# Products of probabilities and values: two units in a row at every second unit

**Profiler page.** The page is one execution under the profiler, slowest core; times in us unless marked ns, Lnnn a source line. Parts: engine busy times, 40 slices in busy tenths (PEclk is TensorE's granted clock), DMA queues, the critical chain, the costliest instruction groups (busy, mean ns, idle before and its releaser), DMA issues.

```text
span 2551.4 us, 58447 instructions
## 1 busy us (share of the span) xinstructions
PE 2128.6 (83%) x24737; PEld 1221.0 (48%) x24838; DVE 1689.3 (66%) x3766; ACT 1264.4 (50%) x2041; POOL 782.0 (31%) x658
## 2 busy tenths in 40 slices
PE   3558988888797886748889999999999999998963
PEld 1346565655565564424345444454444544444432
DVE  5546474656656454348878788788787888777327
ACT  2414334343424211213676667766677666766713
POOL 2132323414143011144424335243362432412110
PEclk8789989999999988877999999999999999999977
DMA  3201010101011011134414233142331322213063
GB/s 97 66 18 43 26 51 18 62 24 51 18 35 35 18 51 47 37 110 113 117 44 121 72 84 118 41 120 76 85 117 35 117 59 76 76 35 124 12 231 132
DMA packets 131541, 179.28 MB, mean 70 GB/s; under 512 B 9121, under 2 KB 95137, under 8 KB 131281
## 3 DMA queue, kind: packets, MB, share of 16 engines
q1 hardware_dynamic: 129104, 175.02, 22.6%
q10 hardware_dynamic: 2176, 0.52, 0.1%
HBM read 97.40 MB, written 77.59 MB: 69 GB/s over the span
## 4 chain that ended last, share of the span: by engine, by line
PE 63%; DVE 22%; ACT 7%; issue 4%; POOL 2%; DMA 1%; SPq 0%; DVEq 0%; POOLq 0%; ACTq 0%
PE general L893 11%; PE general L579 10%; PE out_of_heads L767 9%; DVE maxima L1443 8%; PE scores L722 6%; PE general L565 4%; PE general L904 4%; PE general L545 3%; PE turned_scores L736 3%; PE out_of_heads L653 3%; PE out_of_heads L663 2%; PE scores L611 2%; PE general L553 2%; PE out_of_heads L787 1%; PE scores L671 1%
## 5 line engine op out<-in xcount | busy, mean ns | idle before, releaser
L1443 DVE TENSOR_REDUCE maxima<-scores 128x1 f32<-128x512 f32 (+3 forms) x1536 | 795.3, 552 | 228.9 <-PE scores L698 117.8
L1092 ACT ACTIVATE probs_turned<-turned_scores 128x512 f32<-128x512 f32 x1152 | 679.6, 601 | 354.7 <-PE turned_scores L698 181.4
L722 PE MATMUL scores<-k_stacks,q_stacks 59*128 59x512 bf16 (+3 forms) x1536 | 444.4, 335 | 59.2 <-DVE maxima L1443 51.6
L736 PE MATMUL turned_scores<-q_stacks,k_stacks 61*128 61x512 bf16 (+3 forms) x1536 | 436.1, 329 | 9.4 <-ACT probs_turned L1092 9.4
L722 PEld LDWEIGHTS scores<-k_stacks,q_stacks 59*128 59x128 bf16 x1536 | 124.1, 94 | 285.8 <-DVE maxima L1443 218.1
L1765 POOL TENSOR_TENSOR ln_low<-ln 128x512 bf16<-128x512 f32 x128 | 138.4, 1088 | 286.6 <-DVE ln L1425 262.6
L1744 POOL TENSOR_SCALAR ln<-x_for_attention,ln_mean_var,ln_rstd 128x256 f32<-128x256 f32 x104 | 127.9, 1239 | 187.9 <-DVEq L1532 96.6
L1680 POOL TENSOR_TENSOR state_low<-state_doubled,state_high 128x2048 bf16<-128x2048 f32 x14 | 57.0, 4068 | 363.0 <-ACT state_high L1025 363.0
L1019 ACT ACTIVATE gate_tanhs<-general,feature_vectors 128x512 f32<-128x512 f32 x96 | 66.0, 687 | 204.4 <-PE general L579 200.2
L1408 DVE TENSOR_SCALAR reciprocals<-scores 128x16 f32<-128x16 f32 x64 | 11.1, 173 | 224.4 <-PE scores L671 224.3
L767 PE MATMUL out_of_heads<-probs_turned,values 128*17 128x512 f32 (+3 forms) x1536 | 154.6, 498 | 0.0
(11 more groups left out here) (252 smaller groups left out, 5347.8 us busy)
## 6 DMA issues: line engine op xcount, KB each, us to landing
x_after_attention<-x_residual SPq DMA_DIRECT2D x16, 1024.0 KB, 5.3
x_times_wo<-x_wo_out SPq DMA_DIRECT2D x64, 256.0 KB, 2.1
q_stacks<-q_stack SPq DMA_DIRECT2D x64, 256.0 KB, 4.7
k_stacks<-k_stack SPq DMA_DIRECT2D x64, 256.0 KB, 4.9
x_for_attention<-in_x SPq DMA_DIRECT2D x8, 1024.0 KB, 5.5
x_residual<-in_x SPq DMA_DIRECT2D x8, 1024.0 KB, 5.4
x_for_attention<-x_after_attention SPq DMA_DIRECT2D x8, 1024.0 KB, 5.5
ffn_h<-x_times_wo SPq DMA_DIRECT2D x32, 256.0 KB, 6.1
```

The lines of the kernel that those rows point to most:

```text
L722: mx = pe.matmul(bank_s[:, first * P:(first + tiles) * P], QS[at_s:at_s + QROWS, r, i * P:(i + 1) * P], KS[at_s:at_s + QROWS, r, k0 * P:(k ...
L736: ex = pe.matmul(bank_t[:, first * P:(first + tiles) * P], KS[at_t:at_t + KROWS, r, j * P:(j + 1) * P], QS[at_t:at_t + KROWS, r, i0 * P:(i ...
L1092: nc.scalar.activation(PR[:, s % SLOTS, :], TB[s % 2][:, :], ACT.Exp).then_inc(sem["ex_taken"], 1)
L1443: r = dve.tensor_reduce(MP[:, gg % 2, g, at:at + 1], max_bank[m][:, first * P:(first + tiles) * P], AX.X, ALU.max)
```

**Old kernel.**

| what | value |
|---|---|
| device time, median of 3 | 2546.62 us |
| span of the profiled execution | 2551.4 us |
| TensorE matmul busy | 2128.6 us (83%) |
| VectorE busy | 1689.3 us (66%) |
| ScalarE busy | 1264.4 us (50%) |
| GpSimd busy | 782.0 us (31%) |
| share of the chain that ended last: TensorE, VectorE, ScalarE | 63%, 22%, 7% |

**Computes.**

```python
scores = jnp.einsum('bthd,bshd->bhts', q, k) / jnp.sqrt(jnp.asarray(HD, x.dtype))
scores = scores + alibi[None]
scores = jnp.where(causal[None, None], -jnp.inf, scores)
attn = jax.nn.softmax(scores, axis=-1)
out = jnp.einsum('bhts,bshd->bthd', attn, v).reshape(Bb, Ss, Dd)
return out @ Wo + bo
...
x = x + _L0_attn_b_ref(_layernorm(x, axis=-1), ...)
x = x + _L0_ffn_ref(_layernorm(x, axis=-1), ...)
```

**Patch.** The products of a unit no longer always follow in the unit after it. Of the nine units of a group, 0 and 1 are multiplied in a row where unit 1 was multiplied alone, and so are 2 and 3, 4 and 5, 6 and 7; unit 8 stays alone at its old place. Units 0, 2, 4 and 6 thus come four steps later than before; the matmuls are the same, and so are the functions of all other engines. The ring of 12 slots keeps its size.

```diff
+            def values_due(s):
+
+                unit = s // HEADS - 1
+                if s % HEADS < HEADS - 1 or not 0 <= unit < STEPS // HEADS:
+                    return ()
+                u = unit % NU
+                return (unit,) if u == NU - 1 else (unit - 1, unit) if u % 2 else ()
...
                 attend(s, b, k)
-                if kk % HEADS == HEADS - 1 and 0 < s // HEADS <= STEPS // HEADS:
-                    values_unit(s // HEADS - 1)
+                for unit in values_due(s):
+                    values_unit(unit)
                 if kk == 27 and group_in(gg + 1):
                     turn_max(gg + 1)
```

**Forecast.** The prediction took TensorE to bound the softmax half. From 2546.6 us it took 27 us for 128 merged bursts and added 9 us for VectorE starving and banks not yet free, giving 2529 us, range 2514 to 2546 us.

**Effect.** Run time went up by 0.8%.

The changed kernel takes 2570.76 us against 2547.89 us before (the median of the three runs named above and a fourth), a ratio of 1.008 with a 95% interval of 1.0063 to 1.0097: 0.8% slower, where 0.7% faster was forecast. One execution of the changed kernel that lasted about twice as long as all others is left out.

The account below looks back on a forecast made before the run.

Parts of the forecast that it names:

- TensorE sets the time, so what it saves shortens the kernel: Softmax half: TensorE busy 193.33 of 200 us, so its savings shorten the time unless VectorE or ScalarE takes them back.
- A merged burst saves a switch, about 0.21 us: Softmax half: nine bursts per group of heads become five, 128 merged in all, each saving about 0.21 us, 27 us together.
- The two parts of 0.11 and 0.1 us: Per merged burst: 0.11 us saved at its end, in the scores behind; an estimated 0.1 us at its start, emptying the array.
- VectorE starves in bursts of 1.85 us, which costs 9 us: VectorE's two banks, 1.1 us of work, bridge bursts of about 1.85 us; it starves up to 0.8 us each; part of 9 us.
- A fourth step with nothing behind its scores meets banks not yet free, and VectorE's slack covers most of it: Even units: TensorE meets unfreed banks; VectorE's slack of 40 us in 200 covers most, within the same 9 us loss.
- The ring of probabilities gives no new wait: Ring slots: no new wait, as a unit's products still end before the exponentials that need its slots.
- The strongest way to the other side: Switches are hidden and each of 128 merged bursts starves VectorE, losing 0.1 us: 2560 us; chance of slower 0.07.

**Why the prediction was wrong.**

The forecast was 2529 us, faster by 0.7%; the measured time is 2570.76 us, slower by 0.8%.

**The main cause.** The change takes the products away from the ends of 128 units, and there they had been the work that covered other engines' time. At a unit's end TensorE has written the last pieces into the two general banks (those for projections, output product and gates) and scores into both banks of each form, and it can go on only when ScalarE and VectorE have taken them out. The starts of the steps in the two traces count this. In a sequence, the 16 steps that lost their burst would be 16.5 us shorter without any wait (1.08 or 0.98 us each); they are 12.4 us shorter, and the first steps of the units behind them, whose pieces want the same banks, are 4.4 us longer. This makes 8.5 us of waits in a sequence, 68 us in all. Against them stand 23 us of saved switches between kinds of matmul, and some 27 us by which other steps are shorter, mostly where TensorE had waited already. What remains, 17 us by the steps, is most of the 20 us that the softmax half is longer in the trace and of the 23 us that the kernel is longer in time. TensorE's lower clock adds some 6 us, an estimate.

A kernel with the products of every second unit done twice, and no place left empty, counts the same by times. It takes 2626.44 us, 77 us more than the kernel before, where the changed kernel takes 23 us more. So 132 us of TensorE's work at the 128 places costs only 54 us. Of the 78 us that do not show, about 12 us are the changed kernel's lower clock, and 66 us fill waits, near the 68 us of the steps. With the takes of the banks cut to half of their columns in both kernels, the loss is 4.6 us (2470.92 and 2475.53 us; 10.4 us in the softmax half of the traces). With the exponentials cut as well it is 1.5 us (2460.28 and 2461.74 us), not told from nothing, and the inner sequences are 0.3 us shorter each in the changed kernel.

**TensorE sets the time, so what it saves shortens the kernel.** This step failed. It rested on averages, 193 of 200 us busy and 17.3 us of waits for maxima in 900 us. They count only the waits that the order before leaves over. (Of VectorE's 166.2 us, 157.6 us stood behind scores.) TensorE was so busy because its work stood where it covered them. In the changed kernel it is busy 189.49 of 200 us.

**A merged burst saves a switch, about 0.21 us.** Right for half of the bursts. A burst taken away gives 1.08 us where nothing waits, a second product in a row adds 0.86 us: 0.22 us for a pair. Where turned outputs stand behind the burst it is 0.12 us. This makes 22 to 23 us for the 128, not 27 us. The two parts of 0.11 and 0.1 us behind and ahead of a burst are not shown: the 0.21 us that the first was measured against is the row of the turned scores, another instruction. The Trainium skill, "TensorEngine Tiling (Array Packing)", section "Key Properties", states that changing the tiling mode drains TensorE. The 0.22 us agree with that, as the products use column groups and the scores half arrays, but no run here separates this change from the one between float32 and bfloat16.

**VectorE starves in bursts of 1.85 us, which costs 9 us.** The mechanism was wrong. With every second product doubled and no burst taken away, VectorE starves behind the same long bursts, but the steps behind them have not grown, and TensorE waited 38.5 us for maxima instead of 48.5 us. An engine with slack may starve; what costs is TensorE coming too early, not too late.

**A fourth step with nothing behind its scores meets banks not yet free, and VectorE's slack covers most of it.** The place was named and the size was wrong, by the factor that decides. Averaged slack does not help when the maxima just issued take 0.69 us each and are wanted at once. And the general banks were not thought of: the fourth steps gave back 12.4 us in a sequence in place of 16.5 us, and the first steps behind them grew by 4.4 us, where the first pieces wait for ScalarE's gates, q and k and output product and for VectorE's values. This makes 8.5 us in a sequence, 68 us in all, where the sum had 9 us for everything.

**The ring of probabilities gives no new wait.** Right: among ScalarE's waits in the softmax steps of the changed kernel, no exponential waits for a product to free a ring slot; they all wait for scores.

**The strongest way to the other side** was 0.1 us lost at each merged burst by a starved VectorE and hidden switches, 2560 us. Its direction came true and its reason did not.

**What stays open.** That the saved 22 us come out as a gain once nothing waits was not reached: the closest pair was 1.5 us apart, and its traces show waits left. Two kernels with 16 merged bursts each, at places that the steps call good and bad, took 2548.73 and 2548.63 us, so the effect of a single kind of place is not shown by times. A kernel that leaves out every second product and makes none longer would have counted the empty places directly; it was not run. And the share of the clock is an estimate: the lower level held for 36.3 us of the softmax steps after and 24.5 us before, and its steps were about 13 and 7 us longer than the same steps of other sequences, so about 6 us of the loss.

**What to carry to other kernels.**

Work that looks like mere load on the busiest engine may be what covers the freeing of its banks. Before moving a piece, look at what the engine would issue next without it, and at when the banks for that are taken; a busy share of 97% does not say that the engine would stay so. In these runs it cost nothing to starve an engine that had slack, and it cost 68 us to reach two-bank handovers early. So leave small pieces of work in front of handovers instead of removing them there. And where a difference is small, compare the same steps in two traces beside the times, as the clock and an untouched half of the program can move the times by as much.

**What the runs showed of the hardware.**

A long float32 burst pays nearly the full price of a stretch at TensorE's lower clock. One burst of two products took 3.57 us where others take 1.92 us by the same view:

```profile
1636.82 3.57 PE L767 MATMUL out_of_heads<-probs_turned,values 128*17 128x512 f32 x16
```

```profile
1815.23 1.92 PE L767 MATMUL out_of_heads<-probs_turned,values 128*17 128x512 f32 x24
```

Busy time and granted clock (the third figure from the end) around the slow one:

```profile
1636.00:1641.00 5.00, 4.62 (x36) 1.35 (x37) 3.08 (x9) 2.94 (x5) 0.68 (x1) 0.66 0.54 125
```

The granted clock of that stretch is 0.66, a mean of its two levels, 2.4 and 1.2 GHz. TensorE had waited 0.52 us for maxima just before its last scores ahead of this burst, at the change of sequence. The Trainium skill, "TensorE: Matmul & The Clock Gate", section "Part 1: The HAM clock gate", says that the clock gate knows two levels only, full and half; the burst that took nearly double agrees.

Where the lower clock fell differed with the order of work. In the changed kernel it met the last burst of three of the seven sequences that another follows (steps of 3.76 to 3.94 us in place of 2.28 us), in the kernel before none of them. With every second product doubled the lower level held for 7 us of the softmax steps in all, where it held for 24.5 us before and 36.3 us after.

The matmuls' issue is steady to a degree that I had not expected: away from such stretches and a few steps at the change of sequence and of kinds of work, steps repeat from sequence to sequence to 0.02 us, so that a change can be read step by step. The first half, which the change does not touch, is less steady: it ended 1180.2 us after the start before and 1175.3 us after, and between 1167.0 and 1180.2 us in the nine traces.
